# Two more source tiles of a graph kernel fetched row by row by SyncE and ScalarE instead of gathered by GpSimd

## What was changed

Tile 414 comes by 128 row DMAs of SyncE, five after the other work of each of the group steps 23 to 47 and three in step 48; their row numbers are loaded into SBUF in step 22. Tile 413 comes by 128 row DMAs of ScalarE, three in each of the units 152 to 193 and two in unit 194; their row numbers are loaded in unit 148. Both land in columns of the first sum plane whose part of the nodes is already finished. GpSimd gathers tiles 0 to 412 and nothing behind them. TensorE waits for the rows of 413 ahead of unit 206, for those of 414 and 415 ahead of unit 207, and for no gather there; SyncE's late loads wait for the gathers of unit 206 and no longer for that of unit 207.

```diff
+ROW_STEP = 22
+ROWS_EACH = 5
+SCALAR_UNIT = 152
+SCALAR_EACH = 3
...
+    ROWED = T - 2
+    assert ROWED * P + P + FRESH == E and ROWED % UNIT == 0
...
+        row_place, row_sources = sums[:, 0, 0:F], sums[0:1, 0, F:2 * F].bitcast(I32)
+        scalar_place, scalar_sources = sums[:, 0, 2 * F:3 * F], sums[0:1, 0, 3 * F:4 * F].bitcast(I32)
         def gathered_tile(t):
+            if ROWED <= t < T - 1:
+                return row_place
+            if t == ROWED - 1:
+                return scalar_place
...
-            return (u // RU + 1) * 16 * UNIT - (16 if u == U - 1 else 0)
+            return (u // RU + 1) * 16 * UNIT - (16 if (u + 1) * UNIT == ROWED else 0)
...
+                def load_row_sources():
+                    sp.wait_ge(st_var, PART_AT[2])
+                    sp.dma_start(row_sources, src[ROWED * P:ROWED * P + P].rearrange("(t e) -> t e", t=1)).then_inc(rows_in, 16)
+
+                def load_rows_of_tile(first, last):
+                    sp.wait_ge(rows_in, 16 * 6)
+                    rows = nc.values_load_multi_w_load_instructions(
+                        row_sources[:, first:last], engines=(ENGINE.SP,), min_val=0, max_val=N - 1,
+                        skip_runtime_bounds_check_because="sources are node numbers")[1]
+                    for i, row in enumerate(rows):
+                        sp.dma_start(row_place[first + i:first + i + 1, :],
+                                     x[bass.ds(row, 1), :]).then_inc(rows_in, 16)
...
+                    if g == ROW_STEP:
+                        load_row_sources()
+                    if 0 <= (g - ROW_STEP - 1) * ROWS_EACH < P:
+                        at = (g - ROW_STEP - 1) * ROWS_EACH
+                        load_rows_of_tile(at, min(P, at + ROWS_EACH))
...
-                sp.wait_ge(gather_in[(U - 1) % RU], landed(U - 1))
+                sp.wait_ge(gather_in[(U - 2) % RU], landed(U - 2))
...
-                    if t + 1 == T:
+                    if t + 1 >= ROWED:
                         continue
                     pool.indirect_dma_start(
...
+            def load_scalar_sources():
+                first = (ROWED - 1) * P
+                act.dma_start(scalar_sources, src[first:first + P].rearrange("(t e) -> t e", t=1)).then_inc(etype_rows_in, 16)
+
+            def load_scalar_rows(first, last):
+                act.wait_ge(etype_rows_in, 16 * 5)
+                rows = nc.values_load_multi_w_load_instructions(
+                    scalar_sources[:, first:last], engines=(ENGINE.Activation,), min_val=0, max_val=N - 1,
+                    skip_runtime_bounds_check_because="sources are node numbers")[1]
+                for i, row in enumerate(rows):
+                    act.dma_start(scalar_place[first + i:first + i + 1, :],
+                                  x[bass.ds(row, 1), :]).then_inc(etype_rows_in, 16)
...
+                    if u == SCALAR_UNIT - 4:
+                        load_scalar_sources()
+                    if 0 <= (u - SCALAR_UNIT) * SCALAR_EACH < P:
+                        at = (u - SCALAR_UNIT) * SCALAR_EACH
+                        load_scalar_rows(at, min(P, at + SCALAR_EACH))
...
-                    pe.wait_ge(gather_in[u % RU], landed(u))
-                    if u == U - 1:
-                        pe.wait_ge(rows_in, 16 * (5 + FRESH))
+                    if u * UNIT < ROWED:
+                        pe.wait_ge(gather_in[u % RU], landed(u))
+                    else:
+                        pe.wait_ge(rows_in, 16 * (6 + P + FRESH))
+                    if (u + 1) * UNIT == ROWED:
+                        pe.wait_ge(etype_rows_in, 16 * (5 + P))
```

## The program it belongs to

```python
hsrc = h[src]                      # h = x: 53125 rows of 128 float32
coef = w_comp[etype]
msg = 0
for b in range(8):
    msg = msg + hsrc @ weight[b] * coef[:, b][:, None]
node_repr = relu(segment_sum(msg * norm, dst, num_segments=3125) + bias_param)
x = layernorm(x + node_repr)       # first layer
# second layer
neigh = segment_sum(x[src] + edge_attr, dst, num_segments=3125)
h = ((1 + eps) * x + neigh) @ W1 + b1
h = relu(batchnorm(h) * gamma + beta)
out = layernorm(x + h @ W2 + b2)
```

## The kernel as it stood

| what | value |
| --- | --- |
| time, median of 3 runs | 595.96 us (595.9 to 596.08) |
| the profiled execution's own time | 595.31 us |
| its span | 593.5 us |
| TensorE, matmul | 504.7 us busy, 85% |
| TensorE, weight load | 429.0 us, 72% |
| VectorE | 466.5 us, 79% |
| ScalarE | 220.0 us, 37%; between 400 and 460 us 1.62 us |
| GpSimd | 400.6 us, 67%, all of it before 530 us |
| granted TensorE clock | mean 0.898; 0.94 between 400 and 460 us, 0.90 between 460 and 510, 0.77 between 510 and 540, 0.98 after |
| idle of the engine before L889 (401 gathers) | 123.1 us, 84.7 of it "issue" |
| idle of TensorE before L1226 | 27.7 us, 27.5 of it for the gathers |

### Its profile

One profiled execution on the slowest core, in us unless ns is written; L12 is line 12 of the kernel. 1 busy time (PEld: TensorE's weight loads), 2 busy tenths in 40 slices (PEclk: granted clock), 3 DMA queues, 4 the chain that ended last, 5 costly groups with the idle time before them and its releaser, 6 DMA issues. The chain is left out here.

```text
span 593.5 us, 12989 instructions
## 1 busy us (share of the span) xinstructions
PE 504.7 (85%) x3981; PEld 429.0 (72%) x3981; DVE 466.5 (79%) x1835; ACT 220.0 (37%) x325; POOL 400.6 (67%) x433
## 2 busy tenths in 40 slices
PE   3779878898797969788987889978999798799995
PEld 2459877777686657668676777777999697688675
DVE  5999999989998699889799888983555665645476
ACT  8913545544433354334353444420000000002386
POOL 7777777777777777777777777777777777750000
PEclk9996787796868998879979999997999988788999
DMA  5423766665666396568675875975574867633003
GB/s 144 124 54 88 249 187 184 207 208 166 229 224 231 94 299 198 181 211 242 208 225 191 270 266 177 317 223 183 183 246 138 255 173 204 175 105 118 2 2 109
DMA packets 103349, 108.13 MB, mean 182 GB/s; under 512 B 11500, under 2 KB 90338, under 8 KB 103278
## 3 DMA queue, kind: packets, MB, share of 16 engines
q1 hardware_dynamic: 84028, 77.81, 40.5%
q0 software_dynamic: 13280, 27.22, 16.3%
q10 hardware_dynamic: 5970, 2.24, 1.4%
HBM read 81.67 MB, written 25.56 MB: 181 GB/s over the span
## 5 line engine op out<-in xcount | busy, mean ns | idle before, releaser
L889 POOL DMA_INDIRECT gathered_flat<-in_x_dram,src_i x401 | 384.6, 959 | 123.1 <-issue 84.7
L984 ACT ACTIVATE adj_flat<-psum 128x500 f16<-128x500 f32 (+1 forms) x208 | 127.3, 612 | 191.2 <-PE psum L1250 182.5
L1226 PE MATMUL psum<-weighted,gathered_flat 128*128 128x96 f32 (+1 forms) x808 | 146.4, 310 | 27.7 <-DMA gathered_flat<-in_x_dram,src_i 27.5
L1219 PEld LDWEIGHTS psum<-hot,attrs 128*128 128x128 f32 x832 | 148.8, 217 | 11.8 <-issue 9.2
L1226 PEld LDWEIGHTS psum<-weighted,gathered_flat 128*128 128x128 f32 x808 | 125.0, 217 | 31.9 <-DMA gathered_flat<-in_x_dram,src_i 31.8
L1727 DVE TENSOR_SCALAR etype_hot<-iota_key,key_t 128x300 f16<-128x300 f16 (+1 forms) x416 | 137.4, 333 | 0.0
L1219 PE MATMUL psum<-hot,attrs 128*128 128x12 f32 (+1 forms) x832 | 134.2, 239 | 2.4 <-DVE weighted L1608 2.4
L1250 PE MATMUL psum<-etype_hot 128*128 128x300 f16 (+1 forms) x416 | 128.6, 348 | 3.0 <-DVE etype_hot L1727 2.9
L1724 DVE TENSOR_SCALAR etype_hot<-iota_key,gathered_flat 128x128 f16<-128x128 f16 x416 | 105.9, 255 | 13.1 <-issue 6.9
L1856 DVE TENSOR_TENSOR sums_flat<-psum,sums_flat 128x180 f32 x208 | 71.1, 342 | 26.4 <-PE psum L1219 5.2
L1804 DVE TENSOR_TENSOR sums_flat<-psum,sums_flat 128x132 f32 x160 | 45.8, 292 | 56.4 <-PE psum L1319 27.1
(11 more groups left out here) (168 smaller groups left out, 392.5 us busy)
## 6 DMA issues: line engine op xcount, KB each, us to landing
attrs<-in_edge_attr_dram SPq DMA_DIRECT2D x51, 512.0 KB
adjacency<-adj_flat SPq DMA_DIRECT2D x26, 900.0 KB
coef<-adjacency SPq DMA_DIRECT2D x24, 288.0 KB, 4.9
gathered_flat<-in_x_dram,src_i POOLq DMA_INDIRECT x401
sums_flat<-adjacency SPq DMA_DIRECT2D x10, 576.0 KB, 5.5
sums_flat<-adjacency SPq DMA_DIRECT2D x10, 288.0 KB, 6.0
sums_flat<-adjacency SPq DMA_DIRECT2D x6, 360.0 KB, 6.4
sums_flat<-adjacency SPq DMA_DIRECT2D x11, 144.0 KB, 4.4
```

Source lines behind the costliest of these rows:

```text
L889: pool.indirect_dma_start(gathered_tile(t), None, x[:, :], bass.IndirectOffsetOnAxis((src_slots if t < AHEAD else src_i)[:, t:t + 1], 0)). ...
L984: nc.scalar.activation(window, counts, ACT.Copy).then_inc(counts_copied, 1)
L1219: product = nc.tensor.matmul(last_row(u, i), attrs[:, s * GROUP + j, :], hot_tiles(s, i)[:, u % GU, :], start=(u % 2 == 0 and i == 0), sto ...
L1226: nc.tensor.matmul(unit_psum(u)[:, 0:B, STARTS[i]:STARTS[i] + WIDTHS[i]], gathered_tile(u * UNIT + i), weighted_tiles(u // GU % 2, i)[:, u ...
```

## Measured

About level: a run takes 0.36% less time than it did.

The changed kernel took 593.79 us (median of 12 runs, 591.35 to 596.56), the kernel before beside it 596.02 us (median of 12, 593.65 to 597.21). The ratio is 0.9964, with a 95% interval of 0.9948 to 0.9980: 2.1 us faster (0.36% of 596 us). A second measurement, beside other runs of the kernel before, gave 0.9984 (0.9969 to 0.9999), 1.0 us. The gain is there in both, and is 1 to 2 us.

The account below looks back on a forecast made before the run. The prediction took GpSimd's gathers to pace the loop but TensorE's backlog to gate its end: of 2.5 us less gathering about 0.3 us would show, added row DMAs would hide, giving 595.7 us, range 594.3 to 598.0 us.

Parts of the forecast that it names:

- What the change takes out: GpSimd's gather stream at the loop's end: two gathers fewer, one starting every 1.25 us, so 2.5 us less of gathering.
- How much of it lies on the path: Units 206 and 207: TensorE, working off a backlog, reaches them almost as their gathers land; the end moves about 0.3 us.
- The cap of 1.4 us: Start of unit 207 were there no backlog: 530.95 instead of 532.37 us, so 1.4 us is the most to gain.
- What is added hides: Row DMAs on SyncE (five, 2.35 us per step of about 10 us) and ScalarE (three, 2.3 us per unit) should hide.
- The way to the other side: Row DMAs or later SyncE loads fall onto gathers; TensorE's stand grows some 2 us, to 598.0 us; chance of slower 0.28.
- The range: Span given for the whole kernel's time around the predicted 595.7 us: 594.3 to 598.0 us.

## Looking back

### Why the prediction was wrong: the last gathers did gate the end

The measured outcome is a gain of 2.1 us in one measurement and 1.0 us in another (ratios 0.9964 and 0.9984). To stand is to sit idle in wait of something; units 206 and 207 are the last two of the loop, with the tiles 412 and 413, and 414 and 415; the last bases are the 16 matmuls behind the loop. The main cause of the gain is that GpSimd gathers two tiles fewer, at 1.25 us each, and that the end of its stream of gathers was on the path. Adding two gathers to the kernel before made it 2.1 us slower (1.0035, 1.0019 to 1.0051). Dropping the gathers of tiles 413 and 414 without fetching their rows in any other way gained 0.4 us in one measurement and 1.8 us in another (0.9993 and 0.9969). Keeping them and issuing all 256 row DMAs beside them gave no gain (1.0008, 0.9996 to 1.0021). Over all the kernels measured beside the one before, the six measurements with two or more gathers fewer came out at 0.9964 to 0.9993, the three with none or one fewer at 1.0002 to 1.0008.

- **What the change takes out.** I said that one gather starts every 1.25 us and that 2.5 us leave the stream. That is right: in the profiled executions the last gather starts at 525.78 us instead of 528.64, 2.5 us of it by the count and 0.36 us by the scatter of the two executions.
- **How much of it lies on the path: the step that failed.** I read one trace, saw TensorE idle only 0.16 us for a gather in unit 206, and concluded that its own backlog (matmuls that it still owes from an earlier stand) gates the end, so that about 0.3 us would be gained and 1.4 us at most. The share of the 2.5 us on the path was too small by a factor of three or more: the gain is 1.0 to 2.1 us. A stand of 0.16 us means that gathers and backlog arrive together, not that the backlog rules. With all gathers in place, other executions stood at the end for 0.41 us (rows added) and 1.48 us (the last four attribute loads left out), and one with a single gather less for 1.35 us; in the six executions with two or more gathers fewer, no stand of the matmuls for a gather behind 525 us was over 0.23 us. Whichever of the two comes last sets the end in each execution, and the traced one happened to be one with much backlog: its clock stood at 0.50 from 514 to 522 us and was back near 523.5 us, three microseconds later than in the changed kernel's. In the execution that stood 1.48 us it was back near 520 us.
- **What limits the gain.** Work of the loop itself is a floor. With five gathers fewer still, the stream ended another 6.25 us earlier by the count, and the kernel measured 0.9978 (0.9956 to 0.9999), no faster than the changed one. The floor is not TensorE's backlog alone, which is all that I had counted: the window sums that VectorE adds come in between. In the six executions that had waited for one of the last gathers behind 525 us, TensorE waited 1.01 or 1.02 us for VectorE's last addition ahead of the last bases; in the other five, all with two or more gathers fewer, it waited 1.16 to 2.20 us, and the chain that ended last ran over VectorE there. A part of what TensorE won was thus lost again to VectorE. Adding two gathers costs 2.1 us, removing the first two brings 1 to 2 us, and further ones nothing that shows.
- **The cap of 1.4 us.** It was worked out from the start of the last unit alone, and left out what comes behind a stand. In the execution with one gather less, TensorE stood 1.35 us for the last gathers and its last bases then took 4.34 us at the lower clock, against 2.29 us. Of the five executions with at most one gather dropped, four had last bases of 3.69 to 4.34 us and one of 2.29 us; of the six with two or more dropped, four had 2.29 us and two 3.76 and 3.81 us. That fits a part of the gain coming from the clock, but eleven single executions don't prove it, and the share stays open.
- **What is added hides.** I put five rows at 2.35 us of SyncE and three rows at 2.3 us of ScalarE per unit. It held. ScalarE's longest stretch in the changed kernel (27 rows, nine units, with their register loads) took 21.08 us, 2.34 us a unit. It held up ScalarE's next piece, whose matmuls had ended at 458.19 us, by some 0.6 us; TensorE read that piece only at 461.82 us, and did not wait for it. Five rows took SyncE 1.97 us:

```profile
437.69 21.08 ACTq L1073 DMA_DIRECT2D sums_flat<-in_x_dram  x27
458.82 0.47 ACT L1030 ACTIVATE sums_flat<-psum,bias_col 128x256 f32<-128x256 f32 x1 [21.87 <-DMA sums_flat<-in_x_dram]
...
502.89 1.97 SPq L809 DMA_DIRECT2D sums_flat<-in_x_dram  x5
```

  The Trainium skill, DMA: Bandwidth & Descriptors, section SWDGE vs HWDGE vs iDMA, states that a DMA issued from GpSimd has its descriptors computed by software there, and one of SyncE or ScalarE by hardware. The trace fits that as far as it goes: each gather of 128 rows keeps GpSimd busy for 0.94 us, and five rows issued by SyncE take 1.97 us of its queue and nothing of GpSimd.
- **The way to the other side.** I feared row DMAs falling onto gathers, which would have made it 2 us slower. With rows added and no gather dropped the kernel is at 1.0008, so at most 1.3 us (upper end 1.0021) and by the best estimate 0.5 us are lost that way.
- **The range.** Its low end, 594.3 us, left 0.3 us for scatter under a gain of the full 1.4 us; the three runs known then lay within 0.2 us. Twelve runs of the kernel before spread over 3.6 us, twelve of the changed one over 5.2 us, and the median of 593.79 us fell outside. With a gain of 1.5 us and that scatter, 593 to 596.5 us would have been fair, in hindsight.
- **What stays open.** Why gathers issued near 508 us land late (6.46 us after the issue in the kernel before, 5.26 us in the changed one) is not settled. Leaving out the last four attribute loads in the changed kernel did not remove TensorE's stand there (2.37 us until 513.74 us) nor change the time (0.9977, beside 0.9964 and 0.9984 with them). The other loads of SyncE at that time were not taken out. That one gather less alone brought nothing (1.0007, 0.9994 to 1.0021) was not expected. The traces offer a reason, which no run tests: the gather left out was that of tile 414, and tile 413 gated as well. In the kernel before TensorE waited for 413 until 531.25 us, its work on unit 206 then lasted until 532.31 us, and 414 had landed at 532.33 us, so leaving out 414 alone would have won nearly nothing. The last stand was for 413, too, in the executions with one gather less, with two gathers more, and of the kernel before without four attribute loads.

### What to carry to other kernels

An idle time near zero in front of a transfer says that two chains arrive together: price both sides, since what is removed from one is saved only until the other is reached, while what is added may cost in full (here 2.1 us for two gathers of 1.25 us), and test it by adding work as well as by removing it. A paced stream of an engine that ends on the path (1.25 us a gather) is shortened by moving its last items to engines that wait anyway, but only until the next chain is reached, here that of VectorE's additions. When one kernel's runs spread over several microseconds, one trace of it shows one of its ways to end, and two measurements of the same kernel can differ by as much as the effect (0.9993 and 0.9969 for the same kernel here).

### What the runs showed of the hardware that I had not expected

A DMA of one 512 B row at a register address costs SyncE 0.39 us in a row of five (1.97 us) and ScalarE 0.78 us with its share of the register loads (21.08 us for 27), and 256 of them beside the gathers cost the kernel between nothing and 1.3 us. Dropping 512 KB loads from the last four groups, in the stretch in which TensorE stands for gathers, changed the time by nothing that shows (1.0002, 0.9988 to 1.0016, on the kernel before). In every trace TensorE's clock stood at 0.50 for a stretch behind its stands for gathers that end between 511 and 517 us, and its return differed by over 5 us between executions: it was back at 1.00 by 520 us in the changed kernel's second trace, and stood at 0.50 until nearly 528 us in the first trace of the kernel with neither the two gathers nor the rows, where TensorE was busy without a break (stretch in us; its length, TensorE's busy time and matmuls, granted clock, DMA share, GB/s):

```profile
522.00:524.00 2.00, 2.00 (x13) 0.50 0.22 59
524.00:526.00 2.00, 2.00 (x11) 0.50 0.17 39
526.00:528.00 2.00, 2.00 (x10) 0.51 0.25 66
528.00:530.00 2.00, 2.00 (x18) 1.00 0.00 0
```
